# A conv-attention-MoE block on eight cores: v's convolution ahead of q's taps, and a silu and second norm in two halves

## The chip, the cores and the metric

The kernel runs on the eight cores of one Trainium2 chip. Each core handles one image of the batch (128 channels by 16x16 pixels), all cores run the same program, and no core waits for another. The metric is the device time of the slowest core, in microseconds (us).

Each core has a matmul engine (TensorE: PE, with its weight loads PEld), a vector engine (VectorE: DVE), a scalar engine (ScalarE: ACT), a general engine (GpSimd: POOL) and a queue that issues most DMAs (SP). Every engine works through its own list in order; semaphores tie the lists together. PSUM, where TensorE writes, has eight banks, `bank[0]` to `bank[7]`; `P[i]` is the first 256 columns of bank i.

## The reference, cut to what matters

```python
x = x + conv(groupnorm(x))            # below
t = tokens(x)
t = t + local_attention(layernorm(t)) # 8 heads, windows of 17, 16 window tokens
t = t + moe(layernorm(t))             # 8 experts, 128 -> 512 -> 128, top 2

def conv(fmap):
    fm = chan_layernorm(fmap, g)                     # over the 128 channels
    q = dwconv3x3(conv1x1(fm, wq1), wq_dw)           # each channel: 9 taps
    k = dwconv3x3(conv1x1(fm, wk1), wk_dw)
    v = dwconv3x3(conv1x1(fm, wv1), wv_dw)
    q = softmax(q, over the 16 channels of a head) * scale
    k = softmax(k, over the 256 pixels)
    out = q @ (k^T v)                                # per head
    return conv1x1(silu(out), w_out)
```

The change touches the depthwise convolutions of q and v, the silu at the end of `conv`, and the layernorm ahead of the attention ("second norm").

## The kernel before, in words

Channels lie on the 128 partitions, the 256 pixels along the free axis. The program is one straight line of stages, with no loop over tiles: group norm and first norm, the three convolutions, the linear attention, silu and the 1x1 convolution, the second norm, local attention, third norm, then the eight experts. All matmuls ahead of the experts are float32, which the trace shows as two passes (x2) for each; those of the experts take three products of rounded halves. The order on each engine is written out by hand: the blocks `tensor`, `scalar`, `gpsimd` and `vector` of the listing below.

**The three convolutions.** `first_w` holds the three 1x1 weights; TensorE makes q, k and v of the first norm with them (L460, L461, L477). VectorE multiplies each by the norm's factor `rstd` and writes it into padded images (`q_side[1]`, `kpad`, `v_side[1]`); ScalarE makes the copies shifted left and right (`side_copies`).
- q's nine taps run on TensorE: one matmul with a diagonal of the taps for each tap and each half of 128 pixels, 18 matmuls in three groups of six (L468). The v matmul L477 stands behind the first of these groups.
- k's nine taps run on VectorE (`key_tap`, eight of them) and ScalarE (one, L787), and end in `k` (L1017).
- v's taps are shared out: six run on TensorE behind q's (12 matmuls, L468, into `P[2]`); the three named in `VALUE_TAPS` run as one ScalarE copy with a scale (L791) and two VectorE steps (`value_tap`, L1027) into `v_part`. TensorE adds `v_part` to `P[2]` by two products with the identity (L487).

**From softmax to silu.** VectorE takes the maxima of q and k and subtracts q's (L1019 to L1023), ScalarE takes the exponentials (L794, L796), TensorE turns them. ScalarE copies `ekT` and `vT` (L799, L801) behind two conversions of expert weights (`high_weights`, L758), then loads the silu table (L802), and silu follows the linear attention (L806).

**Silu and second norm.** `P[3]` first receives the centred input (L494). Once `silu` is there, L519 adds the centred output convolution to it. VectorE copies it (`xc2`, L1050) and squares it (`sq2`, L1052); TensorE averages the squares (L524, into `P[1]`); ScalarE turns them into `rstd2` by Ln and Exp (`rsqrt(1, ...)`). TensorE fills the time with the projections of `xc2` (L522, L525), biases (L503) and masks (`place_mask`, L427), and then begins the local scores (`score_blocks`, L543). ScalarE must load the Ln/Exp table (L807) behind silu, and then has a small bias and a weight conversion (L808, L758) ahead of the Ln.

Of the kernel before, what the change touches and what calls it, by code (L numbers as in the profile page):

```python
# [9 lines left out]
ALU = mybir.AluOpType  # L10
ACT = mybir.ActivationFunctionType
# [3 lines left out]
C = 128  # L15
# [76 lines left out]
def hybrid_kernel(nc, x_d, const_d, rows_d, taps_d, conv_d, attn_d, bv_d, gate_b_d, expert_d, comb_d, out_d):  # L92
    with ExitStack() as ctx:
# [183 lines left out]
        def tile(t, k):  # L277
            return t[:, k * C:(k + 1) * C]
# [18 lines left out]
        VALUE_TAPS = (2, 5, 8)  # L297
# [22 lines left out]
        def heads(ap):  # L320
            return ap.rearrange("p (m d) -> p m d", d=D)
# [93 lines left out]
        def _(pe):  # L415
# [45 lines left out]
            mm(P[6], tile(first_w, 1), xc[:, :], start=True, stop=True).then_inc(k_first, 1)  # L461

            def depthwise(m, out, sides, n):

                x = SIDES[n]
                for half in range(2):
                    for y in range(3):
                        t = mm(tile(out, half), neighbours(sides[x], x, y, half), tile(diag[m], 3 * n + y),  # L468
                               start=(n == 0 and half == 0 and y == 0), stop=(m == 0 and n == 2 and y == 2), skip_group_check=True)
                return t  # L470

            for n in range(3):
                pe.wait_ge(diag_made, n + 1)
                pe.wait_ge(q_side_ready, n + 1)
                t = depthwise(0, P[0], q_side, n)
                if n == 0:
                    mm(P[7], tile(first_w, 2), xc[:, :], start=True, stop=True).then_inc(v_first, 1)  # L477
# [16 lines left out]
            mm(P[3], center, X[:, :], start=True, stop=False)  # L494
# [20 lines left out]
            pe.wait_ge(masks_ready, 2)  # L515
            place_mask(P[0], "bandmask", 0)
            pe.wait_ge(fold_copied, 1)
            pe.wait_ge(silu_ready, 1)
            mm(P[3], conv_out_c, silu[:, :], start=False, stop=True).then_inc(centered, 1)  # L519
            mm(P[7], conv_out_wt, silu[:, :], start=True, stop=True).then_inc(conv_done, 1)  # L520
            pe.wait_ge(xc_ready, 2)
            mm(P[6], k_w, xc2[:, :], start=True, stop=True)  # L522
            pe.wait_ge(sq_ready, 2)
            mm(P[1], mean, sq2[:, :], start=True, stop=True).then_inc(var_ready, 1)  # L524
            mm(P[5], q_w, xc2[:, :], start=True, stop=True).then_inc(q_proj, 1)  # L525
            local_bias(0)
            local_bias(NG - 1)
            pe.wait_ge(log_ready, 2)
            place_mask(P[1], "bandmask", 0)
            pe.wait_ge(fold_copied, 1)  # L530
# [207 lines left out]
        def _(act):  # L738
# [67 lines left out]
            S(silu[:, :], P[7], ACT.Silu).then_inc(silu_ready, 1)  # L806
# [4 lines left out]
            rsqrt(1, rstd2[:, :], P[1])  # L811
# [146 lines left out]
        def _(dve):  # L958
# [50 lines left out]
            for t in (0, 2, 3, 4):  # L1009
                key_tap(t)  # L1010
            dve.wait_ge(v_first, 1)
            V.tensor_tensor(side_image(v_side[1]), pixels(P[7]), pixels(rstd[:, :]), ALU.mult).then_inc(v_side_ready, 1)
            for t in range(5, TAPS):
                key_tap(t)
# [3 lines left out]
            dve.wait_ge(qT_ready, 1)  # L1018
            V.tensor_reduce(qmax[:, :], heads(P[0]), AX.X, ALU.max).then_inc(qmax_ready, 1)  # L1019
            dve.wait_ge(k_ready, 1)  # L1020
            V.tensor_reduce(negkmax[:, :], k[:, :], AX.X, ALU.max, negate=True).then_inc(kmax_ready, 1)
            dve.wait_ge(qmax_ready, 1)
            V.tensor_tensor(heads(P[0]), heads(P[0]), per_head(qmax), ALU.subtract).then_inc(qd_ready, 1)  # L1023
# [6 lines left out]
            value_tap(1)  # L1030
            dve.wait_ge(eq_ready, 1)
# [3 lines left out]
            value_tap(2)  # L1035
# [14 lines left out]
            V.tensor_copy(xc2[:, :], P[3]).then_inc(xc_ready, 1)  # L1050
            dve.wait_ge(xc_ready, 2)
            V.tensor_tensor(sq2[:, :], P[3], xc2[:, :], ALU.mult).then_inc(sq_ready, 1)  # L1052
# [6 lines left out]
            dve.wait_ge(rstd_ready, 2)  # L1059
            dve.wait_ge(q_proj, 1)  # L1060
# [12 lines left out]
            V.tensor_tensor(hn[:, :], P[3], rstd2[:, :], ALU.mult).then_inc(hn_ready, 1)  # L1073
# [193 lines left out]
```

## Time and profile before

| what | us |
|---|---|
| median of three runs (lowest, highest) | 71.55 (71.32, 72.09) |
| the profiled execution: its device time | 71.57 |
| span of its slowest core (core 5), first to last instruction | 69.9 |
| spans of its eight cores | 67.4 to 69.9 |
| PE, ACT, DVE, POOL busy on core 5 | 62.9, 44.8, 43.5, 39.2 |

The span leaves 1.67 us of the device time outside. All times in the rows below are microseconds from the span's start on the core named. The chain of waits follows the work that ended last back from the end: whatever stands in it set the time, an engine that does not could have been later. In the chain PE has 77% of the span. A matmul's duration in the timeline includes its way through the array; the next one starts before it ends, so the cost of one in a row is the distance between starts.

### The profile page before, as it was taken

The numbers are of one execution on the slowest core, as the hardware profiler recorded it, in microseconds if no ns is written. First come the engines' busy times: TensorE is split into PE (matmuls) and PEld (weight loads), VectorE is DVE, ScalarE is ACT, GpSimd is POOL, SyncE is SP. The second block draws the span as 40 slices with busy tenths as digits, with TensorE's granted clock in tenths as the row PEclk, the third lists the DMA queues.
The fourth block names the chain that finished last, engine by engine and source line by source line (L and its number), as shares of the span: only waits on it lengthen the run. The fifth ranks groups of instructions, "written<-read, shape, count | busy, mean of one in ns | idle before, by whom it ended". The sixth has DMA issues, their size and how long they took to land.

```text
span 69.9 us, 1750 instructions; the slowest of 8 cores (67.4 to 69.9 us)
## 1 busy us (share of the span) xinstructions
PE 62.9 (90%) x630; PEld 56.2 (80%) x630; DVE 43.5 (62%) x123; ACT 44.8 (64%) x108; POOL 39.2 (56%) x60
## 2 busy tenths in 40 slices
PE   5979899999999799998997959999999999999910
PEld 5959595999998556776996739999999999999900
DVE  2034234968964274857658037897598589999850
ACT  2402359929699876444869587988795968767000
POOL 3904999999999945199940770037600045649100
PEclk9999999999999999999999999999999999999999
DMA  0797999999970000000000000000002960000002
GB/s 0 221 165 185 330 293 292 303 330 337 332 285 14 0 0 0 5 14 0 0 0 9 0 0 0 0 0 9 0 5 67 315 222 11 0 0 0 0 0 75
DMA packets 2780, 6.67 MB, mean 96 GB/s; under 512 B 450, under 2 KB 979, under 8 KB 2772
## 3 DMA queue, kind: packets, MB, share of 16 engines
q1 hardware_dynamic: 2480, 6.42, 29.6%
q10 hardware_dynamic: 292, 0.15, 0.7%
q8 instruction: 5, 0.08, 0.5%
q14 instruction: 3, 0.02, 0.1%
HBM read 6.43 MB, written 0.14 MB: 94 GB/s over the span
## 4 chain that ended last, share of the span: by engine, by line
PE 77%; DVE 6%; ACT 6%; DMA 5%; issue 2%; DVEq 0%; ACTq 0%
PE bank L635 17%; PE bank L666 15%; PE bank L468 11%; DMA X<-in_x 5%; PE bank L581 1%; PE bank L420 1%; PE bank L460 1%; PE bank L690 1%; PE bank L461 1%; PE bank L450 1%; PE bank L454 1%; PE bank L629 1%; PE bank L622 1%; PE bank L522 1%; PE bank L519 1%
## 5 line engine op out<-in xcount | busy, mean ns | idle before, releaser
L910 POOL TENSOR_TENSOR w_split_lo<-expert,w_split_hi 128x512 fp32r<-128x512 f32 x13 | 16.2, 1268 | 4.2 <-ACT w_split_hi L758 4.2
L870 ACT ACTIVATE hid<-bank,expert 128x256 f32<-128x256 f32 x32 | 13.5, 474 | 4.0 <-PE bank L635 3.2
L1163 DVE TENSOR_TENSOR hid_split_lo<-hid,hid_split_hi 128x512 fp32r<-128x512 f32 (+1 forms) x17 | 11.5, 693 | 0.2
L954 POOL TENSOR_TENSOR X<-X,prod_y 128x256 f32<-128x256 f32 x6 | 5.4, 904 | 9.0 <-DVE prod_y L1170 8.6
L635 PE MATMUL bank<-hs_split_hi,w_split_hi 128*128 128x256 f32 x32 | 9.2, 290 | 0.8 <-DVE hs_split_hi L1138 0.8
L635 PE MATMUL bank<-hs_split_hi,w_split_lo 128*128 128x256 f32 x32 | 9.0, 283 | 0.0
L635 PE MATMUL bank<-hs_split_lo,w_split_hi 128*128 128x256 f32 x32 | 8.8, 285 | 0.0
L666 PE MATMUL bank<-hid_split_lo,w_split_hi 128*128 128x256 f32 x28 | 8.1, 291 | 0.0
L666 PE MATMUL bank<-hid_split_hi,w_split_hi 128*128 128x256 f32 x28 | 8.1, 289 | 0.0
L666 PE MATMUL bank<-hid_split_hi,w_split_lo 128*128 128x256 f32 x28 | 7.9, 283 | 0.0
L758 ACT ACTIVATE w_split_hi<-expert 128x512 fp32r<-128x512 f32 x13 | 7.7, 619 | 0.0
L635 PEld LDWEIGHTS bank<-hs_split_hi,w_split_hi 128*128 128x128 f32 x32 | 6.0, 189 | 1.1 <-POOL w_split_lo L910 1.1
L635 PEld LDWEIGHTS bank<-hs_split_hi,w_split_lo 128*128 128x128 f32 x32 | 6.0, 189 | 0.0
L635 PEld LDWEIGHTS bank<-hs_split_lo,w_split_hi 128*128 128x128 f32 x32 | 5.9, 189 | 0.0
L872 ACT ACTIVATE hid_split_hi<-bank,expert 128x256 fp32r<-128x256 f32 x12 | 5.8, 484 | 0.0
L468 PEld LDWEIGHTS bank<-diag,q_side 128*128 128x128 f32 x36 | 5.2, 228 | 0.7 <-POOL diag L901 0.7
L666 PEld LDWEIGHTS bank<-hid_split_hi,w_split_hi 128*128 128x128 f32 x28 | 5.3, 188 | 0.2 <-issue 0.2
L666 PEld LDWEIGHTS bank<-hid_split_lo,w_split_hi 128*128 128x128 f32 x28 | 5.3, 188 | 0.2
L1154 DVE CAST hid_split_hi<-hid 128x512 fp32r<-128x512 f32 (+1 forms) x11 | 4.4, 398 | 1.6 <-ACT hid L870 1.6
L468 PE MATMUL bank<-diag,q_side 128*128 128x128 f32 x36 | 5.4, 313 | 0.0
L666 PEld LDWEIGHTS bank<-hid_split_hi,w_split_lo 128*128 128x128 f32 x28 | 5.3, 189 | 0.0
L434 PE MATMUL bank<-const-float32-0.0 128*128 128x256 f32 x17 | 4.3, 437 | 0.8 <-PEq L1260 0.8
(262 smaller groups left out, 145.3 us busy)
## 6 DMA issues: line engine op xcount, KB each, us to landing
expert<-in_expert SPq DMA_DIRECT2D x8, 514.5 KB, 11.9
share<-comb_rows SPq DMA_DIRECT2D x4, 256.0 KB, 3.6
con<-in_const SPq DMA_DIRECT2D x1, 342.0 KB, 9.6
attn_w<-in_attn SPq DMA_DIRECT2D x1, 324.0 KB, 8.7
conv_w<-in_conv SPq DMA_DIRECT2D x1, 199.0 KB, 3.3
taps_w<-in_taps ACTq DMA_DIRECT2D x1, 137.0 KB, 3.4
X<-in_x SPq DMA_DIRECT2D x1, 128.0 KB, 3.2
out<-X SPq DMA_DIRECT2D x1, 128.0 KB, 1.7
```

The costliest lines, as they stand in the source:

```text
L420: t = transpose(dst[:, k * C:(k + 1) * C], tile(src, first + k), ident)
L434: mm(P[i], zero.broadcast_to([C, C]), zero.broadcast_to([C, PIX]), start=True, stop=True)
L468: t = mm(tile(out, half), neighbours(sides[x], x, y, half), tile(diag[m], 3 * n + y), start=(n == 0 and half == 0 and y == 0), stop=(m == ...
L635: return mm(P[f], tile(w_split[e][0][a], f), hs_split[b][:, :], start=(a, b) == PASSES[0], stop=(a, b) == PASSES[-1])
L666: t = mm(P[FT + e % Y_BANKS], tile(w_split[e][1][a], f), hid_split[e % 2][b][:, f * PIX:(f + 1) * PIX], start=(f == 0 and (a, b) == PASSES ...
L758: S(w_split[e][layer][0][:, :], raw_weight(e, layer), ACT.Copy).then_inc(w_hi, 1)
L870: S(hid[e % 2][:, pixel], P[f], ACT.Gelu, bias=b1(e, f)).then_inc(gelu_done, 1)
L872: S(hid_split[e % 2][0][:, pixel], P[f], ACT.Gelu, bias=b1(e, f)).then_inc(gelu_hi, 1)
L910: G.tensor_tensor(w_split[e][layer][1][:, :], raw_weight(e, layer), w_split[e][layer][0][:, :].bitcast(F32), ALU.subtract).then_inc(w_read ...
L954: G.tensor_tensor(X2[:, :], X2[:, :], prod_y[e % Y_BANKS][:, :], ALU.add).then_inc(added, 1)
L1154: V.tensor_copy(hid_split[e % 2][0][:, part], hid[e % 2][:, part]).then_inc(hid_hi, 1)
L1163: V.tensor_tensor(low, hid[e % 2][:, part], high.bitcast(F32), ALU.subtract).then_inc(hid_lo, 1)
```

## The change

v's 1x1 matmul moves from behind q's first group of taps to directly behind k's. On VectorE, v's image is written behind two of k's taps instead of four. `VALUE_TAPS` gains tap 6: TensorE's second group of v taps loses one tap (two matmuls), VectorE has three value taps instead of two, and two of them move ahead of the maximum of q. `silu`, the second norm's copy, squares, averages, Ln and Exp are each cut into columns 0 to 127 and 128 to 255, the halves in banks of their own (`P[3]` and `P[1]`; the averages in `P[2]` and `P[0]`). Both averages stand ahead of the projections, and the mask for `P[0]`, which stood ahead of the silu wait, now stands with the other two.

VectorE from k's first tap to q's maximum, before (`bank1` and `bank4` gather k's taps, `v_side1` is v's middle image, `bank7` holds v's product and then its taps outside TensorE):

```order
L996 TENSOR_SCALAR bank1<-kpad,taps_w 128x256
L1005 SCALAR_TENSOR_TENSOR bank1<-kpad,taps_w,bank1 128x256
L1002 SCALAR_TENSOR_TENSOR bank4<-kpad,taps_w,bank4 128x256
L1005 SCALAR_TENSOR_TENSOR bank1<-kpad,taps_w,bank1 128x256
L1012 TENSOR_TENSOR v_side1<-bank7,rstd 128x256
L1002 SCALAR_TENSOR_TENSOR bank4<-kpad,taps_w,bank4 128x256
L1005 SCALAR_TENSOR_TENSOR bank1<-kpad,taps_w,bank1 128x256
L999 SCALAR_TENSOR_TENSOR k_acc<-kpad,taps_w,bank4 128x256
L1005 SCALAR_TENSOR_TENSOR bank1<-kpad,taps_w,bank1 128x256
L1017 TENSOR_TENSOR k<-bank1,k_acc 128x256
L1019 TENSOR_REDUCE qmax<-bank0 128x16
```

The same stretch of VectorE in the changed kernel:

```order
L1006 TENSOR_SCALAR bank1<-kpad,taps_w 128x256
L1015 SCALAR_TENSOR_TENSOR bank1<-kpad,taps_w,bank1 128x256
L1022 TENSOR_TENSOR v_side1<-bank7,rstd 128x256
L1012 SCALAR_TENSOR_TENSOR bank4<-kpad,taps_w,bank4 128x256
L1015 SCALAR_TENSOR_TENSOR bank1<-kpad,taps_w,bank1 128x256
L1012 SCALAR_TENSOR_TENSOR bank4<-kpad,taps_w,bank4 128x256
L1015 SCALAR_TENSOR_TENSOR bank1<-kpad,taps_w,bank1 128x256
L1009 SCALAR_TENSOR_TENSOR k_acc<-kpad,taps_w,bank4 128x256
L1015 SCALAR_TENSOR_TENSOR bank1<-kpad,taps_w,bank1 128x256
L1027 TENSOR_TENSOR k<-bank1,k_acc 128x256
L1032 SCALAR_TENSOR_TENSOR bank7<-v_side2,conv_w,bank7 128x256 x2
L1038 TENSOR_REDUCE qmax<-bank0 128x16
```

`v_side1` comes two taps sooner, and two value taps stand between `k` and `qmax`.

TensorE from the linear attention's last product to the local scores, before (`masks` and `minus_pad` are additive masks, `attn_w` the projection weights):

```order
L514 MATMUL bank<-qc,context 128x256 [waits ctx_masked,qc_copied]
L427 MATMUL bank<-masks,ident_rounded 128x256 [waits masks_ready]
L519 MATMUL bank<-silu,folded 128x256 [waits silu_ready,fold_copied]
L520 MATMUL bank<-silu,conv_w 128x256
L522 MATMUL bank<-xc,attn_w 128x256 [waits xc_ready]
L524 MATMUL bank<-sq,mean 128x256 [waits sq_ready]
L525 MATMUL bank<-xc,attn_w 128x256
L503 MATMUL bank<-bv,minus_pad 128x128 x2
L427 MATMUL bank<-masks,ident_rounded 128x256 [waits log_ready]
L427 MATMUL bank<-masks,ident_rounded 128x256 [waits fold_copied]
L534 MATMUL bank<-bv,ones 128x128 [waits x1_ready]
```

The same stretch of TensorE in the changed kernel:

```order
L514 MATMUL bank<-qc,context 128x256 [waits ctx_masked,qc_copied]
L517 MATMUL bank<-silu,folded 128x128 [waits silu_ready,fold_copied]
L519 MATMUL bank<-silu,folded 128x128 [waits silu_ready]
L520 MATMUL bank<-silu,conv_w 128x256
L522 MATMUL bank<-sq,mean 128x128 [waits sq_ready]
L524 MATMUL bank<-sq,mean 128x128 [waits sq_rest]
L527 MATMUL bank<-xc,attn_w 128x256 [waits xc_rest,xc_ready]
L528 MATMUL bank<-xc,attn_w 128x256
L503 MATMUL bank<-bv,minus_pad 128x128 x2
L427 MATMUL bank<-masks,ident_rounded 128x256 [waits masks_ready,log_rest]
L427 MATMUL bank<-masks,ident_rounded 128x256
L427 MATMUL bank<-masks,ident_rounded 128x256 [waits log_ready]
```

The first projection, which had only the copy `xc2` to wait for, now stands behind both averages and so behind both squares; one mask has moved from ahead of the silu wait to behind the biases.

The diff, with only the context left out:

```diff
-VALUE_TAPS = (2, 5, 8)
+VALUE_TAPS = (2, 5, 8, 6)
...
     mm(P[6], tile(first_w, 1), xc[:, :], start=True, stop=True).then_inc(k_first, 1)
+    mm(P[7], tile(first_w, 2), xc[:, :], start=True, stop=True).then_inc(v_first, 1)
...
         for half in range(2):
-            for y in range(3):
+            for y in range(3 if (m, n) != (1, 1) else 2):
...
         t = depthwise(0, P[0], q_side, n)
-        if n == 0:
-            mm(P[7], tile(first_w, 2), xc[:, :], start=True, stop=True).then_inc(v_first, 1)
...
     pe.wait_ge(first_w_ready, 2)
-    mm(P[3], center, X[:, :], start=True, stop=False)
+    mm(P[3][:, 0:C], center, X[:, 0:C], start=True, stop=False)
+    mm(P[1][:, C:], center, X[:, C:], start=True, stop=False)
...
     mm(P[7], context[:, :], qc[:, :], start=True, stop=True).then_inc(lin_ready, 1)
-    pe.wait_ge(masks_ready, 2)
-    place_mask(P[0], "bandmask", 0)
...
     pe.wait_ge(silu_ready, 1)
-    mm(P[3], conv_out_c, silu[:, :], start=False, stop=True).then_inc(centered, 1)
+    mm(P[3][:, 0:C], conv_out_c, silu[:, 0:C], start=False, stop=True).then_inc(centered, 1)
+    pe.wait_ge(silu_ready, 2)
+    mm(P[1][:, C:], conv_out_c, silu[:, C:], start=False, stop=True).then_inc(centered_rest, 1)
     mm(P[7], conv_out_wt, silu[:, :], start=True, stop=True).then_inc(conv_done, 1)
+    pe.wait_ge(sq_ready, 2)
+    mm(P[2][:, 0:C], mean, sq2[:, 0:C], start=True, stop=True).then_inc(var_ready, 1)
+    pe.wait_ge(sq_rest, 2)
+    mm(P[0][:, C:], mean, sq2[:, C:], start=True, stop=True).then_inc(var_rest, 1)
     pe.wait_ge(xc_ready, 2)
+    pe.wait_ge(xc_rest, 2)
     mm(P[6], k_w, xc2[:, :], start=True, stop=True)
-    pe.wait_ge(sq_ready, 2)
-    mm(P[1], mean, sq2[:, :], start=True, stop=True).then_inc(var_ready, 1)
...
     local_bias(NG - 1)
+    pe.wait_ge(log_rest, 2)
+    pe.wait_ge(masks_ready, 2)
+    place_mask(P[0], "bandmask", 0)
+    place_mask(P[1], "bandmask", 0)
     pe.wait_ge(log_ready, 2)
-    place_mask(P[1], "bandmask", 0)
-    pe.wait_ge(fold_copied, 1)
...
     act.wait_ge(lin_ready, 1)
-    S(silu[:, :], P[7], ACT.Silu).then_inc(silu_ready, 1)
+    S(silu[:, 0:C], P[7][:, 0:C], ACT.Silu).then_inc(silu_ready, 1)
+    S(silu[:, C:], P[7][:, C:], ACT.Silu).then_inc(silu_ready, 1)
...
-    rsqrt(1, rstd2[:, :], P[1])
+    rsqrt(1, rstd2[:, 0:C], P[2][:, 0:C])
+    act.wait_ge(var_rest, 2)
+    S(rstd2[:, C:], P[0][:, C:], ACT.Ln, bias=eps[:, :]).then_inc(log_rest, 1)
+    act.wait_ge(log_rest, 2)
+    S(rstd2[:, C:], rstd2[:, C:], ACT.Exp, scale=-0.5).then_inc(rstd_rest, 1)
...
     dve.wait_ge(taps_in, 16)
-    for t in (0, 2, 3, 4):
+    for t in (0, 2):
...
     V.tensor_tensor(side_image(v_side[1]), pixels(P[7]), pixels(rstd[:, :]), ALU.mult).then_inc(v_side_ready, 1)
-    for t in range(5, TAPS):
+    for t in range(3, TAPS):
...
+    def value_tap(i):
+        dve.wait_ge(vt_part, i)
+        V.scalar_tensor_tensor(v_part[:, :] if i == len(VALUE_TAPS) - 1 else P[7], value_image(i), value_weight(i), P[7],
+                               ALU.mult, ALU.add).then_inc(vt_part, 1)
+    value_tap(1)
+    value_tap(2)
...
     V.tensor_tensor(heads(P[0]), heads(P[0]), per_head(qmax), ALU.subtract).then_inc(qd_ready, 1)
-    def value_tap(i):
-        dve.wait_ge(vt_part, i)
-        V.scalar_tensor_tensor(v_part[:, :] if i == len(VALUE_TAPS) - 1 else P[7], value_image(i), value_weight(i), P[7],
-                               ALU.mult, ALU.add).then_inc(vt_part, 1)
-    value_tap(1)
+    value_tap(3)
...
     V.reciprocal(qrec[:, :], qsum[:, :]).then_inc(q_norm, 1)
-    value_tap(2)
...
     dve.wait_ge(centered, 2)
-    V.tensor_copy(xc2[:, :], P[3]).then_inc(xc_ready, 1)
+    V.tensor_copy(xc2[:, 0:C], P[3][:, 0:C]).then_inc(xc_ready, 1)
     dve.wait_ge(xc_ready, 2)
-    V.tensor_tensor(sq2[:, :], P[3], xc2[:, :], ALU.mult).then_inc(sq_ready, 1)
+    V.tensor_tensor(sq2[:, 0:C], P[3][:, 0:C], xc2[:, 0:C], ALU.mult).then_inc(sq_ready, 1)
+    dve.wait_ge(centered_rest, 2)
+    V.tensor_copy(xc2[:, C:], P[1][:, C:]).then_inc(xc_rest, 1)
+    dve.wait_ge(xc_rest, 2)
+    V.tensor_tensor(sq2[:, C:], P[1][:, C:], xc2[:, C:], ALU.mult).then_inc(sq_rest, 1)
...
     dve.wait_ge(rstd_ready, 2)
+    dve.wait_ge(rstd_rest, 2)
...
                            const("headscale").unsqueeze(2).broadcast_to(by_head_query), ALU.add, ALU.mult).then_inc(qwin_ready, 1)
-    V.tensor_tensor(hn[:, :], P[3], rstd2[:, :], ALU.mult).then_inc(hn_ready, 1)
+    V.tensor_tensor(hn[:, :], xc2[:, :], rstd2[:, :], ALU.mult).then_inc(hn_ready, 1)
```

## Rows read from the trace of the kernel before

**Rows 1.** All cores: span from first to last instruction, and mean granted TensorE clock; core 5.

```profile
core 5: 69.9 us, clock 1.000
```

**Rows 2.** Timeline of PE, core 5, convolutions: start, duration, line, operation, count, [idle before].

```profile
9.84 1.09 PE L460 MATMUL bank<-xc,first_w 128*128 128x256 f32 x2
10.72 1.06 PE L461 MATMUL bank<-xc,first_w 128*128 128x256 f32 x2
11.76 2.51 PE L468 MATMUL bank<-diag,q_side 128*128 128x128 f32 x12
14.11 0.60 PE L477 MATMUL bank<-xc,first_w 128*128 128x256 f32 x2
...
17.22 2.84 PE L468 MATMUL bank<-diag,v_side 128*128 128x128 f32 x24
```

**Rows 3.** Core 3 by windows: stretch, length, busy (PE, PEld, DVE, ACT, POOL), clock, DMA.

```profile
9.00:12.00 3.00, 3.00 (x14) 2.15 (x13) 1.53 (x4) 2.79 (x9) 3.00 (x5) 0.65 1.01 361
```

**Rows 4.** Timeline of DVE, core 5, k's first tap to q's maximum.

```profile
12.27 0.49 DVE L996 TENSOR_SCALAR bank<-kpad,taps_w 128x256 f32<-128x256 f32 x1
12.80 0.49 DVE L1005 SCALAR_TENSOR_TENSOR bank<-kpad,taps_w,bank 128x256 f32<-128x256 f32 x1
13.20 0.48 DVE L1002 SCALAR_TENSOR_TENSOR bank<-kpad,taps_w,bank 128x256 f32<-128x256 f32 x1
...
14.74 0.43 DVE L1012 TENSOR_TENSOR v_side<-bank,rstd 128x256 f32<-128x256 f32 x1 [0.67 <-PE bank L477]
...
16.84 0.42 DVE L1017 TENSOR_TENSOR k<-bank,k_acc 128x256 f32<-128x256 f32 x1
17.42 0.42 DVE L1019 TENSOR_REDUCE qmax<-bank 128x16 f32<-128x256 f32 x1 [0.15 <-PE bank L468]
```

**Rows 5.** Timeline of ACT, core 5, weight copies to vT.

```profile
19.32 1.14 ACT L758 ACTIVATE w_split_hi<-expert 128x512 fp32r<-128x512 f32 x2
20.36 0.37 ACT L799 ACTIVATE ekT<-bank 128x256 f32<-128x256 f32 x1
20.77 0.38 ACT L801 ACTIVATE vT<-bank 128x256 f32<-128x256 f32 x1
```

**Rows 6.** Chain of waits that ended last, core 5: start, duration, engine, tile, line.

```profile
23.28 0.39 ACT silu L806
...
23.81 0.68 PE bank L519 x2
...
24.51 0.44 DVE xc L1050
...
24.99 0.70 PE bank L522 x2
```

**Rows 7.** Timeline of PE, core 5, silu to the local scores.

```profile
22.89 0.47 PE L427 MATMUL bank<-masks,ident_rounded 128*128 128x256 f32 x1
...
25.99 0.59 PE L525 MATMUL bank<-xc,attn_w 128*128 128x256 f32 x2
...
27.15 0.50 PE L427 MATMUL bank<-masks,ident_rounded 128*128 128x256 f32 x2
...
28.85 0.26 PE L543 MATMUL bank<-ak_edge,qpar 32*32 32x32 f32 x8
```

**Rows 8.** Timeline of DVE, core 5, a 144-column half; the second norm's end.

```profile
8.71 0.31 DVE L980 COPY xc<-bank 128x144 f32<-128x144 f32 x1 [1.30 <-ACT sq L769]
...
27.14 0.43 DVE L1061 TENSOR_TENSOR aq<-bank,rstd 128x256 f32<-128x256 f32 x1 [1.23 <-ACT rstd L751]
```

**Rows 9.** Timeline of ACT, core 5: a 112-column half; the weight copy ahead of the Ln.

```profile
10.32 0.34 ACT L774 ACTIVATE rstd<-bank,eps 128x112 f32<-128x112 f32 x1
...
25.18 0.61 ACT L758 ACTIVATE w_split_hi<-expert 128x512 fp32r<-128x512 f32 x1
```

**Rows 10.** Timeline of DVE on core 3: k's first tap, q's maximum.

```profile
11.29 0.49 DVE L996 TENSOR_SCALAR bank<-kpad,taps_w 128x256 f32<-128x256 f32 x1
...
15.65 0.42 DVE L1019 TENSOR_REDUCE qmax<-bank 128x16 f32<-128x256 f32 x1
```

## The prediction

> **What bounds the kernel now.** I began with the cores. The time is that of the slowest, core 5, whose span is 69.9 us [rows 1], and the device time of this execution is 71.57 us, 0.02 above the median of the runs, so the sum below is made against 71.57. The chain of waits of core 5 is PE's for 77% of the span. From q's first product to the linear attention it never leaves PE, and every us of PE work there looks as if it were on the path. That has to be checked in the timelines, because a chain names only who was last, not who was next to last.
>
> Two things come out of the timelines. First, PE runs at half speed when the convolutions begin: two products of 256 columns are 0.88 us apart (9.84 to 10.72), and the first twelve passes of q's taps take 2.51, while 24 of v's take 2.84 [rows 2]. These are TensorE's two levels, 1.2 and 2.4 GHz. The granted clock of core 3, 0.65 over 9 to 12 us, is a mixture of the two [rows 3]; for core 5 the clock column reads 1.00 throughout [rows 1], which its durations contradict, so I go by the durations. Second, after silu PE is in the chain again [rows 6], but as the last of three: VectorE's squares and ScalarE's Ln and Exp run beside it.
>
> **The change part by part. 1: v's product ahead of q's taps.** k's product starts at 10.72 and holds PE for 0.88, to 11.60; q's taps start at 11.76, so PE stands 0.16 us. The moved product fills that and runs 11.60 to 12.48, at half speed. The speed rises late in q's first group, and PE is busy up to there in both kernels, so I take the moment as unmoved. Then 0.16 us more of half-speed work is done before it, worth 0.08 at full speed: q's last tap and the first v tap come at 17.14, not 17.22 [rows 2]. Bounds: 0 and 0.16.
>
> On VectorE, v's image waited for PE: its row shows 0.67 idle, and as the next instruction normally begins some 0.09 before the last one ends (12.80 + 0.49 against 13.20), the loss is 0.76 [rows 4]. Now the product is there at 11.60 + 1.06 = 12.66, before the image's turn at 13.20. So k is formed at 16.84 - 0.76 = 16.08.
>
> **2: four value taps.** The new order puts two of them behind k: the first 0.33 after it (0.42 less the overlap), the second, which needs the first's result, 0.53 later (12.27 to 12.80), and the maximum of q 0.40 after that (12.80 to 13.20) [rows 4]: 16.08 + 0.33 + 0.53 + 0.40 = 17.34. q itself, ready at 17.42 before, is ready at 17.34. A tie: the maximum moves 0.08 earlier, and there is no slack left on this core.
>
> On PE four passes of v's taps go: 24 take 2.84 less about 0.17 of way through the array, 0.11 each, so 0.45. What waits for them is ScalarE's copy of vT. Ahead of it in ScalarE's list stand two weight conversions, started at 19.32 behind the exponentials, and ekT at 20.36; vT began at 20.77, and a copy can follow another by 0.30 (0.37 or 0.38 less the same overlap), so at 20.66 [rows 5]. Of the 0.45 us only 0.11 arrive. The rest becomes PE standing ahead of the product with vT. The queue itself starts 0.08 earlier with the maximum of q. Together silu moves by **-0.19**, from 23.28 [rows 6] to 23.09. Bounds of this part: -0.61 (all of 0.45 and 0.16) and +0.71 (rival C).
>
> **3: silu and norm in halves.** The prices of halves are bounded by the rows of the first norm, which is cut at 144: a copy of 144 columns takes 0.31 [rows 8], an Ln of 112 takes 0.34 [rows 9]. I take 0.30 for 128 columns on VectorE, 0.28 for half a silu (0.39 whole). The first half of silu ends at 23.37; as before, PE follows 0.14 later and needs 0.68 less 0.22 for half as many columns: 23.51 to 23.97. Copy 24.00 to 24.30, square 24.33 to 24.63, second copy 24.54 to 24.84, second square 24.87 to 25.17. The four are in one row on VectorE, so the last square ends only about 0.2 before that of the uncut pair (0.44 each from 24.51). PE then takes 0.06 to start (the copy ends at 24.95 or just before, PE starts at 24.99 [rows 6]): the second average at 25.23.
>
> This is where the order bites. Before, PE began k's projection at 24.99, while VectorE still squared. Now both projections stand behind the averages: k's at 25.45, q's at 25.89. From q's projection to the scores before took 28.85 - 25.99 = 2.86 [rows 7], and now one mask more: a single pass of 256 columns, 0.22, which before ran at 22.89 inside the wait for silu and cost nothing [rows 7]. Scores at 25.89 + 2.86 + 0.22 = 28.97, against 28.85: later by 0.12. Without the 0.19 gained upstream this part costs **+0.31**. Bounds: each of the four VectorE halves 0.05 shorter or longer, 0.2 in all, and PE's pieces 0.05: +0.05 to +0.55.
>
> ScalarE does not decide. The table load and the weight conversion follow the silu's end (23.58, was 23.66), so the conversion ends at 25.71, not 25.79 [rows 9]; four half steps of at most 0.38 then end by 27.1, where `aq` started at 27.14 before [rows 8]. The factor comes no later than now, and PE comes later, so what VectorE derives from it stays hidden. The saving that halves could bring on Ln and Exp is covered by the conversion ahead of them: the averages are there at 25.2, and ScalarE is busy until 25.7.
>
> The Trainium skill, "VectorE: DVE Perf Modes", section on the TRN2 errata, speaks against such a cut: each instruction pays a fixed latency, a large tile once, small tiles each time. The rows agree in kind (144 columns 0.31 [rows 8], 256 columns 0.44 [rows 6]). By its table (120 cycles and one for each column at 0.96 GHz) half a copy from PSUM would be 0.26, an estimate; the sum would then be 0.16 lower, 71.53.
>
> **4: the rest.** `hn` reads `xc2` in place of the bank: the same size, beside other work, 0. POOL's list is unmoved. No DMA moves. Behind the scores every step waits for one of the steps before it, so the shift is carried to the end. **Sum: 71.57 - 0.19 + 0.31 = 71.69, say 71.7.**
>
> **The rivals.** A is the forecast.
>
> B, the gain arrives. If ScalarE were not behind the conversions, all of 0.53 would arrive ahead of silu; if the halves left PE no waits in the norm, the projections would follow the output convolution at once and the scores come about 0.5 earlier. Against the first stands ScalarE's row without a gap [rows 5], against the second the four VectorE steps in one row. The second alone gives 71.1, both 70.7. It decides if half a step on VectorE costs under 0.2.
>
> C, slower: VectorE takes PE's place ahead of the softmax. By part 2 the maximum of q cannot start less than 5.07 after k's first tap (17.34 - 12.27). On core 3, whose TensorE rises earlier, it started 15.65 - 11.29 = 4.36 after it [rows 10]. There the two taps cost 0.71, and then, with the exponentials and copies behind it, 0.71 - 0.11 + 0.31 = 0.91. In this profile core 3 reaches that point 1.77 before core 5 and stays hidden. If the slowest core of the timed runs has an early rise, the time is 71.57 + 0.91 = 72.5; halfway, 72.1. It decides as soon as q's taps end less than 5.07 after k's first tap on the slowest core. For it: on core 5 the two are even, so any slower value tap is paid at once. Against: what makes a core slowest here is the late rise.
>
> D, the first half of the change does nothing: if q's end does not move and vT's copy is held by the conversions entirely, the -0.19 goes and the norm's cost stays, 71.9.
>
> **How the numbers follow.** A 0.57, B 0.13, C 0.15, D 0.15. Under 1% (0.72 us, about what a measurement can tell from none) lie all of A and D, two thirds of B and half of C. Slower by more: half of C and a little for long halves, 0.10. Faster by more: 0.07. Same 0.83. The range runs from B's 71.1 to 72.3 between C's two values; it leaves out B with both gains and the upper half of C, with some 0.05 for runs that differ for other reasons.
>
> **What would show it.** In the new profile: v's image without a wait and before q's second group; the maximum of q 5.0 to 5.1 after k's first tap; vT's copy directly behind ekT, and PE idle ahead of the product that uses it; PE idle twice, about 0.3 each, ahead of the averages; a conversion ending after both averages; q's projection about 0.1 before where it was, and scores 0.1 later. I am wrong if q's projection starts before 25.5 (the halves are cheap: B), if the maximum of q lags q's last tap by 0.3 or more on the slowest core (C), or if vT's copy moves by more than 0.3 (the conversions were no bound).

## The result, and the profile after

| | before | changed |
|---|---|---|
| median of 20 runs each, us | 71.59 | 71.96 |
| lowest, highest, us | 70.85, 72.43 | 71.64, 72.86 |
| ratio to before, 95% interval | | 1.009 [1.0067, 1.0113] |

The forecast was 71.7 us in a range of 71.1 to 72.3. The time lies in the range, and the ratio at the edge between "within 1%" and "slower by over 1%". The medians are 0.37 us apart; the ratio stands for more, some 0.64 us, because it compares the fast runs alone and so leaves out the longest of the kernel before.

The profiled execution of the changed kernel took 72.51 us. Its cores, as span and mean granted clock (before: [rows 1]):

```profile
core 0: 69.6 us, clock 1.000
core 1: 70.7 us, clock 0.971
core 2: 70.8 us, clock 0.974
core 3: 68.6 us, clock 0.975
core 4: 70.1 us, clock 1.000
...
core 6: 68.6 us, clock 0.975
core 7: 70.7 us, clock 0.973
```

Core 2, the slowest, is not the core that was slowest before, and the cores start their convolutions at different times. So the stretches below are measured from k's first tap on VectorE, and only then compared.

**The convolutions.** VectorE and TensorE on core 2 (start, duration, engine, line, operation, count, [idle before it]); before: [rows 2, 4]:

```profile
11.32 1.06 PE L462 MATMUL bank<-xc,first_w 128*128 128x256 f32 x2
12.02 0.49 DVE L1006 TENSOR_SCALAR bank<-kpad,taps_w 128x256 f32<-128x256 f32 x1
...
12.94 0.42 DVE L1022 TENSOR_TENSOR v_side<-bank,rstd 128x256 f32<-128x256 f32 x1
...
15.82 0.42 DVE L1027 TENSOR_TENSOR k<-bank,k_acc 128x256 f32<-128x256 f32 x1
16.16 1.00 DVE L1032 SCALAR_TENSOR_TENSOR bank<-v_side,conv_w,bank 128x256 f32<-128x256 f32 x2
16.32 2.40 PE L469 MATMUL bank<-diag,v_side 128*128 128x128 f32 x20
...
17.07 0.42 DVE L1038 TENSOR_REDUCE qmax<-bank 128x16 f32<-128x256 f32 x1
```

v's product follows k's, v's image waits for nothing, and q's maximum starts 17.07 - 12.02 = 5.05 after k's first tap. It starts 0.75 after v's first tap (16.32); before, on all eight cores, that was 0.19 or 0.20 (17.42 against 17.22 on core 5). So on core 2 VectorE is late by 0.55 and TensorE is not.

**The way to silu.** ScalarE on core 2, same columns, and the weight load (PEld) ahead of TensorE's product with `vT`; before: [rows 5, 6]:

```profile
18.96 1.14 ACT L763 ACTIVATE w_split_hi<-expert 128x512 fp32r<-128x512 f32 x2
...
20.00 0.37 ACT L804 ACTIVATE ekT<-bank 128x256 f32<-128x256 f32 x1
...
20.27 0.38 ACT L806 ACTIVATE vT<-bank 128x256 f32<-128x256 f32 x1
...
20.70 0.52 PEld L498 LDWEIGHTS bank<-vT,ekT 128*128 128x128 f32 x4 [0.19 <-ACT vT L806]
...
22.78 0.28 ACT L811 ACTIVATE silu<-bank 128x128 f32<-128x128 f32 x1 [0.19 <-PE bank L514]
```

ScalarE goes through conversions, `ekT` and `vT` without a gap, and TensorE's weight load waits 0.19 for `vT`. Silu comes 10.76 after k's first tap; on core 5 before it was 23.28 - 12.27 = 11.01, on core 3 10.22.

**Silu to scores.** Core 2, same columns; before: [rows 7 to 9]:

```profile
23.20 0.46 PE L517 MATMUL bank<-silu,folded 128*128 128x128 f32 x2 [0.46 <-ACT silu L811]
...
23.69 0.29 DVE L1062 COPY xc<-bank 128x128 f32<-128x128 f32 x1 [1.03 <-PE bank L517]
23.72 0.60 PE L520 MATMUL bank<-silu,conv_w 128*128 128x256 f32 x2
...
24.36 0.30 PEld L522 LDWEIGHTS bank<-sq,mean 128*128 128x128 f32 x2 [0.45 <-DVE sq L1064]
24.37 0.49 PE L522 MATMUL bank<-sq,mean 128*128 128x128 f32 x2
24.54 0.29 DVE L1068 TENSOR_TENSOR sq<-bank,xc 128x128 f32<-128x128 f32 x1
24.74 0.61 ACT L763 ACTIVATE w_split_hi<-expert 128x512 fp32r<-128x512 f32 x1
24.89 0.30 PEld L524 LDWEIGHTS bank<-sq,mean 128*128 128x128 f32 x2 [0.23 <-DVE sq L1068]
24.89 0.49 PE L524 MATMUL bank<-sq,mean 128*128 128x128 f32 x2
25.25 0.35 ACT L754 ACTIVATE rstd<-bank,eps 128x128 f32<-128x128 f32 x1
25.65 0.59 PE L528 MATMUL bank<-xc,attn_w 128*128 128x256 f32 x2
...
28.63 0.15 PEld L548 LDWEIGHTS bank<-ak_edge,qpar 32*32 32x32 f32 x8 [0.33 <-issue]
```

TensorE's weight loads wait for VectorE's squares ahead of both averages. Counted by starts, L520's two passes (0.22 each) end at 24.16 and the first average starts at 24.37, its two of 0.11 end at 24.59 and the second starts at 24.89: TensorE stands 0.21 and 0.30, with both projections queued behind. From silu's start to the scores it is 28.63 - 22.78 = 5.85, and 5.84 to 5.86 on the other cores; before it was 5.57 or 5.58 on all eight. This is +0.28, where +0.31 was forecast. It is made of two pieces: q's projection (L528 here, L525 before) starts 2.87 behind silu (25.65 - 22.78) instead of 2.71 (25.99 - 23.28), and from there to the scores it is 2.98 (28.63 - 25.65) instead of 2.86 (28.85 - 25.99), within 0.01 on all eight cores of both kernels.

**New behind the scores.** Core 2 by windows: length, busy time (PE, PEld, DVE, ACT, POOL), granted clock, DMA share, GB/s:

```profile
28.00:29.00 1.00, 1.00 (x45) 0.67 (x47) 0.82 (x3) 0.34 (x1) 0.12 (x1) 1.00 0.04 8
29.00:30.00 1.00, 1.00 (x45) 0.72 (x34) 0.42 (x1) 0.34 (x2) 0.92 (x2) 0.75 0.10 25
30.00:31.00 1.00, 1.00 (x3) 0.86 (x3) 0.42 (x1) 0.12 (x1) 1.00 (x2) 0.50 0.00 0
31.00:32.00 1.00, 1.00 (x5) 0.77 (x3) 0.41 (x2) 0.72 (x3) 0.92 (x2) 0.50 0.00 0
32.00:33.00 1.00, 1.00 (x58) 0.91 (x58) 0.38 (x2) 0.38 (x1) 1.00 (x2) 0.54 0.00 0
```

The granted clock falls from 2.4 to 1.2 GHz (0.50) in the middle of the attention, with TensorE shown busy throughout, and returns before 33 us. Cores 1 and 7 show the same. From the scores to the third norm these cores need 13.67 to 13.69, the other five 12.49 or 12.50 (before: 12.49 or 12.50 on all eight). Such a fall costs 1.18 us where it happens, and in this execution the three cores that have it are the three slowest.

### The profile page after: what moved, and what is told of

It reads as the page before. It is cut to its first block, busy times and chain, and to the rows that moved or that the text cites. A ratio compares the mean times of both kernels' runs of the same rounds, so it can differ in the third digit from the quotient of the medians.

```text
span 70.8 us, 1762 instructions; the slowest of 8 cores (68.6 to 70.8 us)
## 1 busy us (share of the span) xinstructions
PE 63.9 (90%) x632; PEld 57.1 (81%) x632; DVE 44.3 (63%) x126; ACT 45.0 (64%) x111; POOL 39.3 (56%) x60
## 4 chain that ended last, share of the span: by engine, by line
PE 70%; DVE 14%; ACT 5%; DMA 4%; issue 2%; DVEq 0%; ACTq 0%
PE bank L640 17%; PE bank L671 15%; DMA X<-in_x 4%; DVE bank L1015 2%; PE bank L548 2%; PE bank L556 2%; PE bank L420 2%; PE bank L564 1%; DVE bank L1032 1%; PE bank L586 1%; PE bank L460 1%; PE bank L461 1%; PE bank L695 1%; PE bank L568 1%; PE bank L454 1%
## 5 line engine op out<-in xcount | busy, mean ns | idle before, releaser
L469 PEld LDWEIGHTS bank<-diag,q_side 128*128 128x128 f32 x36 | 4.5, 200 | 0.2
L434 PEld LDWEIGHTS bank<-const-float32-0.0 128*128 128x128 f32 x17 | 3.8, 331 | 0.8 <-issue 0.8
```

What stands on the lines that cost most here:

```text
L434: mm(P[i], zero.broadcast_to([C, C]), zero.broadcast_to([C, PIX]), start=True, stop=True)
```

## The experiments

The theory was that the convolution half is worth almost nothing, that the norm half costs about 0.3 by TensorE's order and not by its halves, and that the falls of the clock come on top. Rivals: the halves themselves are dear; VectorE's value taps are the loss; the falls are the loss. "q's maximum" below is its start behind k's first tap, "silu" that of silu, in us.

### Each half of the change alone

The first kernel is the one before with the convolution part of the diff only, the second with the silu and norm part only.

> The convolution half of the change on the kernel before; silu and norm as before. Theory (the norm half pays: its waits let TensorE fall to half speed behind the scores on some cores): no core at granted clock 0.50 between 28 and 33 us; silu comes 10.75 us after k's first tap (11.0 before on the late-rising core, 10.4 on the early ones); ratio 0.996 to 1.001. Rival (the convolution half pays, since VectorE's two taps ahead of q's maximum delay the cores whose clock rises early by 0.35 us and so lift the slowest of eight): ratio 1.003 or more without any such fall.

> The norm half of the change on the kernel before; the convolutions as before. Theory: silu to scores 5.85 us (5.57 before), and on one or two cores in eight a stretch of about 3.4 us at granted clock 0.50 behind the scores, which costs 1.2 us there; ratio 1.005 to 1.010. Rival (the convolution half pays): only the 0.28 us, ratio 1.004 or less, and no fall of the clock.

Convolution alone: 1.0007 [0.9969, 1.0044], q's maximum at 5.04 to 5.07 and silu at 10.74 to 10.77 on every core. Norm alone: 1.0056 [1.0022, 1.009], silu to scores 5.84 or 5.85 on every core, and a fall of the clock on cores 3 and 4. The loss is in the norm half; the convolution half is worth nothing that this interval, about 0.27 us to either side, can tell.

### The order of the projections

The changed kernel with k's projection ahead of the second average:

```diff
-            pe.wait_ge(sq_rest, 2)
-            mm(P[0][:, C:], mean, sq2[:, C:], start=True, stop=True).then_inc(var_rest, 1)
             pe.wait_ge(xc_ready, 2)
             pe.wait_ge(xc_rest, 2)
             mm(P[6], k_w, xc2[:, :], start=True, stop=True)
+            pe.wait_ge(sq_rest, 2)
+            mm(P[0][:, C:], mean, sq2[:, C:], start=True, stop=True).then_inc(var_rest, 1)
```

> The changed kernel, with k's projection moved ahead of the second average, into TensorE's wait for the second half's square. Theory on the order: silu to scores 5.45 us in place of 5.85, since ScalarE still is no bound; on the clock: less idle, so fewer falls or none; ratio 0.996 to 1.001. Rival (ScalarE's Ln and Exp bound the norm, not TensorE's order): silu to scores stays at 5.7 or more, ratio 1.005 or more.

And the kernel before, nothing halved, with k's projection moved behind its one average:

```diff
-            pe.wait_ge(xc_ready, 2)
-            mm(P[6], k_w, xc2[:, :], start=True, stop=True)
             pe.wait_ge(sq_ready, 2)
             mm(P[1], mean, sq2[:, :], start=True, stop=True).then_inc(var_ready, 1)
+            pe.wait_ge(xc_ready, 2)
+            mm(P[6], k_w, xc2[:, :], start=True, stop=True)
```

> The kernel before with one thing changed: k's projection stands behind the average of the squares (full width), as both projections do in the changed kernel; nothing is halved. Theory (the order on TensorE is what the norm half pays): silu to scores goes from 5.57 to about 6.0 us on every core, since the projection's 0.43 us leaves the wait for the squares; ratio 1.004 to 1.008. Rival (the halves themselves pay, by their more and shorter instructions): silu to scores stays within 0.1 of 5.57. On the clock: if idle time ahead of the average makes it fall, one core in eight or so falls between 28 and 33 us.

The first gave 1.0013 [0.997, 1.0055] and 5.58 to 5.59 from silu to scores: the loss of 0.28 is gone, though not by the 0.40 expected. The second gave 1.0094 [1.0048, 1.014] and 6.00 or 6.01 on every core. TensorE and the silu of ScalarE on core 0 of the second:

```profile
22.68 0.39 ACT L806 ACTIVATE silu<-bank 128x256 f32<-128x256 f32 x1 [0.18 <-PE bank L514]
...
24.85 0.70 PE L522 MATMUL bank<-sq,mean 128*128 128x256 f32 x2 [0.54 <-DVE sq L1052]
...
25.39 0.59 PE L524 MATMUL bank<-xc,attn_w 128*128 128x256 f32 x2
25.82 0.59 PE L525 MATMUL bank<-xc,attn_w 128*128 128x256 f32 x2
```

The projection had filled the 0.54 in which VectorE squares. Moving it alone, with nothing cut, costs 0.43: the order is the cause. Against this kernel the changed one gains back 0.15 (5.85 against 6.00): q's projection starts 0.27 earlier behind silu (2.87 against 25.82 - 22.68 = 3.14), and the mask that now stands behind the biases, and here does not, takes 0.12 of that again (2.98 against 2.86).

### What the value taps do

The kernel before with v's product first, and the three old value taps in their old places:

```diff
             mm(P[6], tile(first_w, 1), xc[:, :], start=True, stop=True).then_inc(k_first, 1)
+            mm(P[7], tile(first_w, 2), xc[:, :], start=True, stop=True).then_inc(v_first, 1)
...
-                if n == 0:
-                    mm(P[7], tile(first_w, 2), xc[:, :], start=True, stop=True).then_inc(v_first, 1)
...
-            for t in (0, 2, 3, 4):
+            for t in (0, 2):
...
-            for t in range(5, TAPS):
+            for t in range(3, TAPS):
```

> The kernel before with v's product ahead of q's taps and v's image two taps sooner; still three value taps, in their old places. Theory (the value taps ahead of q's maximum are what holds the early cores): on cores whose clock rises early q's maximum comes 4.3 to 4.6 us after k's first tap, as before, and not 5.05 as in the changed kernel; on late ones 5.05 to 5.1. Rival (the moved product itself delays q there): 4.8 or more on early cores too.

In its one profiled run, q's maximum is at 4.14 to 5.02 and silu at 9.99 to 10.87 on the eight cores, against 5.04 to 5.11 and 10.74 to 10.89 in the changed kernel, with the two taps ahead. Core 1:

```profile
15.70 2.84 PE L469 MATMUL bank<-diag,v_side 128*128 128x128 f32 x24
15.90 0.42 DVE L1018 TENSOR_REDUCE qmax<-bank 128x16 f32<-128x256 f32 x1 [0.38 <-PE bank L469]
```

VectorE waits for q again (0.38), and q's maximum follows v's first tap by 0.20. The two taps ahead of the maximum are what keeps every core at 5.04 or more.

### What stands ahead of vT

The convolution half, and the two weight conversions that stood between the exponentials and `ekT` moved ahead of the exponentials (`high_weights(3, 8)` for `(3, 6)`, and `high_weights(6, 8)` gone).

> The convolution half alone, with ScalarE's two weight conversions that stand ahead of ekT and vT moved ahead of the exponentials, into its wait for q's maximum. Theory (these two conversions keep the 0.45 us taken off TensorE from arriving): on late cores the copy of vT starts about 2.95 us after q's maximum in place of 3.20, and silu 10.5 us after k's first tap in place of 10.75; on early cores the conversions may still be waiting for their weights, and silu there gains nothing or loses. Rival (TensorE's own row is the bound): silu stays at 10.7 or more.

One profiled run, 74.29 us. On cores 1 to 5 silu came at 10.52 to 10.57, so about 0.2 of the lost 0.34 does arrive once the conversions are out of the way. On cores 0, 6 and 7 ScalarE stood at the moved conversions until their weights were loaded. Core 0, ScalarE and TensorE:

```profile
17.23 1.15 ACT L757 ACTIVATE w_split_hi<-expert 128x512 fp32r<-128x512 f32 x2 [2.91 <-DMA expert<-in_expert]
19.27 1.15 ACT L757 ACTIVATE w_split_hi<-expert 128x512 fp32r<-128x512 f32 x2 [0.89 <-DMA expert<-in_expert]
...
21.26 0.69 PE L420 MATMUL bank<-ident,ek 128*128 128x128 f32 x2 [3.94 <-ACT ek L795]
```

The exponentials were queued behind a DMA, TensorE was idle for 3.94, and silu came at 14.96. The conversions are the bound that the prediction named, and their old place is what hid that transfer.

### A better order for the halves

The kernel before with the norm in halves, but k's projection between the averages, one mask back in the wait for silu, the biases behind the masks, and ScalarE's weight conversion behind the Ln and Exp:

```diff
+            pe.wait_ge(sq_ready, 2)
+            mm(P[2][:, 0:C], mean, sq2[:, 0:C], start=True, stop=True).then_inc(var_ready, 1)
             pe.wait_ge(xc_ready, 2)
+            pe.wait_ge(xc_rest, 2)
             mm(P[6], k_w, xc2[:, :], start=True, stop=True)
-            pe.wait_ge(sq_ready, 2)
-            mm(P[1], mean, sq2[:, :], start=True, stop=True).then_inc(var_ready, 1)
+            pe.wait_ge(sq_rest, 2)
+            mm(P[4][:, C:], mean, sq2[:, C:], start=True, stop=True).then_inc(var_rest, 1)
...
-            high_weights(9, 10)
...
+            S(rstd2[:, C:], rstd2[:, C:], ACT.Exp, scale=-0.5).then_inc(rstd_rest, 1)
+            high_weights(9, 10)
```

> The norm half alone, in another order: the mask for bank 0 back in the wait for silu (the second average goes to bank 4), k's projection between the averages, biases behind the masks, and ScalarE's weight conversion behind Ln and Exp. Theory (halves can gain, the order lost it): silu to scores 5.25 us (5.57 before, 5.85 in the changed kernel), ratio 0.993 to 0.998. Rival (halving costs whatever the order): 5.5 or more, ratio 1.0 or more.

1.0017 [0.9969, 1.0066], and silu to scores 5.56 or 5.57 instead of 5.25. VectorE, GpSimd and TensorE on core 0:

```profile
26.59 1.27 POOL L921 TENSOR_TENSOR w_split_lo<-expert,w_split_hi 128x512 fp32r<-128x512 f32 x1 [2.30 <-ACT w_split_hi L764]
...
27.18 0.71 DVE L1086 TENSOR_SCALAR ak_edge<-ak_raw,conv_w 128x48 f32<-128x48 f32 x1
...
28.04 0.23 PE L549 MATMUL bank<-ak_edge,qpar 32*32 32x32 f32 x5 [0.42 <-DVE ak_edge L1086]
```

The small `ak_edge`, 0.24 in the changed kernel, took 0.71 here and ended at 27.89, 0.03 behind GpSimd's `w_split_lo` (27.86); on all eight cores it took 0.71 and ended 0.03 to 0.05 behind that step. The moved conversion had released that GpSimd instruction into VectorE's way, and TensorE stood 0.42 for it. By the Trainium skill, "SBUF — State Buffer", section "Who interferes with whom", a `tensor_scalar` can take the port pair that VectorE shares with GpSimd, and the one that comes second is blocked until the first has finished; the rows of `ak_edge` agree. Not every `TENSOR_SCALAR` is held so: `qpar` ran from 26.75 to 27.27, inside the same GpSimd step, and took 0.52 as in the changed kernel. So that GpSimd step was moved behind VectorE's next signal (`low_weights(2, 10)` becomes `(2, 9)`, and `low_weights(9, 10)` follows `aqs_ready`):

> The rearranged norm half of the run before, with GpSimd's tenth weight split put behind VectorE's aqs, so that it no longer runs beside VectorE's small steps after aq. Theory (there VectorE's ak_edge took 0.71 us in place of 0.24 because it ended only with GpSimd's split): ak_edge back at 0.24 us, silu to scores 5.1 us (5.57 before, 5.56 in the run before), ratio 0.991 to 0.996. Rival (TensorE's row bounds it there anyway): 5.4 or more, ratio 1.0.

0.9917 [0.9883, 0.995], 71.1 us, and 5.09 or 5.10 on every core. Core 0:

```profile
21.82 0.28 ACT L812 ACTIVATE silu<-bank 128x128 f32<-128x128 f32 x1 [0.19 <-PE bank L515]
...
24.42 0.60 PE L531 MATMUL bank<-xc,attn_w 128*128 128x256 f32 x2
...
26.52 0.24 DVE L1087 TENSOR_SCALAR ak_edge<-ak_raw,conv_w 128x48 f32<-128x48 f32 x1
...
26.91 0.26 PE L549 MATMUL bank<-ak_edge,qpar 32*32 32x32 f32 x7
```

`ak_edge` is back at 0.24, and the whole of this norm gains 0.48 on every core. Most of that is not ahead of q's projection, where TensorE waits for the squares: the projection starts 2.60 behind silu (24.42 - 21.82) instead of 2.71, a gain of 0.11. The other 0.37 lies behind it, 2.49 to the scores (26.91 - 24.42) instead of 2.86, where the same biases and masks stand in another order; these figures are within 0.01 on all eight cores. No run has the new order without the halves, so what the halves add is not shown. They, or ScalarE's conversion behind the Ln and Exp, do make VectorE earlier: `ak_edge`, which the scores read, ends 4.94 behind silu here and 5.20 before.

### With each form of the convolutions

The last kernel with the convolution half of the change, and with v's product first but the old value taps:

> The same norm together with the convolution half of the change. If the convolution half is worth nothing for the slowest of eight cores (late cores gain 0.25 us, early ones lose 0.4): silu to scores 5.1 us and the same ratio as the kernel without it, within 0.003. If it gains: lower by 0.003 or more. If it pays: higher by 0.003 or more.

> The same norm with v's product ahead of q's taps and three value taps in their old places. Expected: late cores gain 0.1 us ahead of silu and early ones lose nothing, so a ratio 0.001 to 0.002 below that of the norm alone. Rival (three taps on TensorE and VectorE hide it): the same as the norm alone.

The first: 0.9956 [0.9919, 0.9993], 71.3 us, q's maximum at 5.05 on every core. The second: 0.9889 [0.984, 0.9939], 70.88 us, the fastest of all, though its interval overlaps that of the norm alone; q's maximum at 4.14 to 4.81. Its core 0:

```profile
16.51 2.84 PE L469 MATMUL bank<-diag,v_side 128*128 128x128 f32 x24
16.71 0.42 DVE L1030 TENSOR_REDUCE qmax<-bank 128x16 f32<-128x256 f32 x1 [0.59 <-PE bank L469]
```

The runs of these two kernels hardly meet (71.07 and more against 71.08 and less), so the taps ahead of the maximum cost. That the earlier product gains by itself is not shown.

### The fall of the clock

The changed kernel with TensorE's three waits behind the linear attention filled with extra products: four ahead of silu, two ahead of each average, of zeros in the first kernel and of the centring matrix with the input in the second, which has a helper of its own in the same places.

```diff
             mm(P[7], context[:, :], qc[:, :], start=True, stop=True).then_inc(lin_ready, 1)
+            keep_clock(6, 4)
...
+            keep_clock(6, 2)
             pe.wait_ge(sq_ready, 2)
...
+            keep_clock(6, 2)
             pe.wait_ge(sq_rest, 2)
```

> The changed kernel, with products of zeros (one pass of 256 columns each) in TensorE's waits: four ahead of silu, two ahead of each average; nothing reads them. Theory (the idle time ahead of the norm makes the clock fall): no core at 0.50 between 28 and 33 us, scores to third norm 12.5 us on all cores; ratio 1.001 to 1.005 to the kernel before, that is 0.4 to 0.7% under the changed kernel. Rival (the fall has another cause, such as the small products of the scores themselves): cores still fall, ratio 1.009 as now.

> The changed kernel with the same eight extra products as the kernel with filled waits, in the same three waits of TensorE, but of real data (the centring matrix with the input) instead of zeros. The cause of the fall of TensorE's clock behind the scores is open. If the fall comes from the array doing no work in these waits, and products of zeros do not count as work, the share of cores with a mean granted clock of 0.9745 or less goes from 17% (the changed kernel) and 21% (filled with zeros) back to the 8% of the kernel before or lower, and the ratio to the kernel before falls to about 1.003. If the waits have nothing to do with it, the share stays at 15 to 25% and the ratio at 1.004 to 1.009. In either case silu to the local scores stays 5.85 and the maximum of q 5.05 behind k's first tap; if the products push the averages, silu to the scores is up to 0.1 longer.

Zeros: 1.0041 [1.0005, 1.0076], silu to scores 5.85. Its profile has no such fall, but over its runs 19% of the cores (15 of 80) have a mean clock of 0.9745 or less, against 16% (25 of 152) for the changed kernel and 9% (55 of 624) before. The profiled cores with such a fall and no other low stretch have 0.971 to 0.974; between 0.966 and 0.9745 are 12 of 80, 23 of 152 and 12 of 624, as 43 of the 55 before are lower still. This is a rough sign, as a mean does not tell where the clock was low, but none that the filling removed the falls. Data: 1.0381 [1.0327, 1.0436]. The float32 data took two passes each where the zeros took one. Core 0:

```profile
22.82 1.89 PE L438 MATMUL bank<-X,center 128*128 128x256 f32 x8
```

These held TensorE past silu, and the scores came 7.98 behind it. Its profile has no fall behind the scores. The share of 15% says little here: core 4 of its profile has a mean of 0.970 from the start of the convolutions alone. So much moved that it settles nothing.

Seen over all profiles, falls at 28 to 33 us are on 8 of 32 cores of four kernels (the changed one 3, norm alone 2, order alone 2, the rearranged norm with the collision 1), and on none of the 80 other cores. In each of these four TensorE stood idle between silu and the scores for longer than in the others just before: twice ahead of the averages (the changed kernel and the norm alone), once for 0.54 (order alone), or once for 0.42 ahead of the scores (the collision). That is a pattern and not a cause shown: the share of low means stayed in the kernel that had the waits filled with zeros, and 9 of 88 cores of the kernel with the projection between the averages are between 0.966 and 0.9745 as well. One other fall lies between the convolutions and the end of the experts, on core 0 with the conversions moved: from about 20.8 to 24.2, and there it begins inside the 3.94 in which TensorE is idle. What brings the falls behind the scores stays open.

## Why the prediction was right or wrong

**v's product and image: as forecast in order, the size not told.** v's image is written without a wait, at 12.94 on core 2. v's first tap on TensorE began 4.84 and 4.90 behind k's first tap on cores 0 and 5, where it comes latest, against 4.95 on core 5 before: 0.05 to 0.11 earlier, 0.08 forecast. But it ranges from 4.16 to 4.95 over the eight cores before, so two cores cannot show 0.08.

**q's maximum: the size right, the reading wrong.** 5.07 was forecast, 5.05 measured, and it was called a tie. That was so on core 5 of one profile. In the changed profile the maximum follows v's first tap by 0.21 on cores 0 and 5, and by 0.75 to 1.07 on the other six. The prediction named a lag of 0.3 or more on the slowest core as the sign of rival C, and core 2 shows it.

**The way to silu: this step failed.** -0.19 was forecast. On a core like core 5 it was -0.25 (11.01 to 10.76). But over the 40 cores of the five profiled kernels with the old convolutions silu came at 10.12 to 11.21, 10.59 in the mean, and in the changed kernel at 10.74 to 10.89 on all. So 29 of those 40 lose. The premise "what makes a core slowest here is the late rise" was drawn from one core: cores also start 1.8 us apart (k's first tap at 10.48 to 12.27 before). If silu is put at 10.75 on every core of those five profiles, the last of the eight silus moves by -0.26, +0.48, +0.01, -0.30 and +0.05: an estimate of 0.00 in the mean. Alone, the half measured 1.0007, with an interval that has room for -0.19 (0.9973); added to the better norm, it was 0.2 us slower in the medians. The term was about 0, not -0.19. C's mechanism was right and its price wrong: not 0.71 on the core that counts, but enough to eat the gain.

**The conversions ahead of vT: as forecast.** `vT` follows `ekT` directly, TensorE waits 0.19, and moving them gave 0.2 on the cores whose weights were there.

**The norm's halves: the mechanism as forecast, the size partly by luck.** +0.28 on every core against +0.31, with TensorE standing 0.21 and 0.30 ahead of the averages, about 0.3 each forecast. Two misses nearly cancel in it. The mask was put at 0.22 and took 0.12 (2.98 against 2.86). q's projection was put 2.80 behind silu (25.89 - 23.09) and came 2.87 behind. Half steps on VectorE took 0.28 and 0.29, taken as 0.30. By the Trainium skill, "VectorE: DVE Perf Modes", section on the TRN2 errata, half a copy was estimated at 0.26; the trace puts it between the two and decides. The conversion ended at 25.35 and the Ln directly behind it (25.25, by the usual overlap): ScalarE's gain was covered, as said.

**The clock: not foreseen at all.** No rival had TensorE falling to 1.2 GHz behind the scores. Where it falls it costs 1.18. Over the runs compared its weight is small: the slowest core averages 70.28 us in the changed kernel and 70.19 if cores with a mean clock of 0.9745 or less are left out, about 0.1, an estimate. In the kernel before, leaving out those between 0.966 and 0.9745 takes off 0.01.

The sum as measured: 0.28 for the norm, about 0 for the convolutions, about 0.1 for the falls, 0.38, against 0.37 between the medians; against the 0.64 of the ratio some is left unexplained. The forecast was 0.12. Rival D (the convolutions do nothing, 71.9) was nearest. That 71.96 lies in the range is owed to the room left for C and D, as one of the two terms failed and the falls were not in the sum.

## What to carry to other kernels

Before cutting a step in halves to overlap it, look at what already fills its waits: here one projection filled them, and the loss went only when it was put back between the halves. When a rearranged stage gains, see where in it: here 0.37 of 0.48 came where steps had changed places, and only 0.11 where the halves had been expected to gain. A "tie" read on the slowest core is a loss on every core that was faster there, so read the same distance on all cores first. When a step is moved, look at what it releases on other engines: one GpSimd instruction, released earlier, took back 0.47.

## What was not expected of the hardware

A VectorE step of 48 columns took 0.71 instead of 0.24 while a GpSimd step of 1.27 ran, on eight of eight cores, and ended 0.05 us behind it or less. And TensorE's granted clock can fall to 1.2 GHz for about 3.4 us in the middle of a kernel although the profile shows TensorE at 0.96 to 1.00 busy in every us of the fall on the three cores.
